# Two 512-column dummy matmuls ahead of each tile's decay matmuls in an mLSTM recurrence

### What does this kernel compute?

```python
log_D = where(causal, fg_mat + ig[..., None, :], neg_inf)   # S x S per batch and head
m = max(log_D, axis=-1)
D = exp(log_D - m)
scores = einsum('bhid,bhjd->bhij', q, k) / sqrt(DH)
C = scores * D
n = maximum(abs(C.sum(-1)), exp(-m))
h = einsum('bhij,bhjd->bhid', C, v) / (n + eps)
```

### What was edited?

Ahead of each tile's first decay matmul TensorE issues two matmuls of zeros, 128 x 128 by 128 x 512 in bf16, into the bank that the decay matmuls then overwrite (the first of them has `start=True`).

```diff
                             b, j = t // TPB, t % TPB
                             if t >= 2:
                                 e.wait_ge(d_ready, t - 1)
+                            keep_warm(e, t % 2, 2)
                             rows = slice(32 * b, 32 * b + 32)
                             dm, st = bank[t % 2], bank[2 + t % 2]
                             e.matmul(dm[:, :], ones_r[rows, :], mh_own[rows, j, :, :], start=True, stop=False)
```

### What does the profiler show before the change?

How to read it: one execution, slowest core, us unless ns; L and a number is a source line. 1 busy time by engine, 2 the same in 40 slices (tenths; PEclk the granted TensorE clock), 3 DMA queues, 4 the chain that set the end, 5 groups by cost and what they waited for, 6 DMA issues and landing times. The chain is left out here.

```text
span 663.2 us, 9140 instructions
## 1 busy us (share of the span) xinstructions
PE 474.0 (71%) x2810; PEld 372.4 (56%) x2810; DVE 441.8 (67%) x1303; ACT 219.6 (33%) x474; POOL 302.8 (46%) x383
## 2 busy tenths in 40 slices
PE   6999999894192369999975999999978888400000
PEld 2678766563062136666644988998967788400000
DVE  6587566347689933455571688988767776867556
ACT  1356442110361153232132555555634444200000
POOL 2405336302777057777163500000577774277774
PEclk8899999657596755555567999999988998855555
DMA  8997000000111001111014999666767875222221
GB/s 292 384 388 263 1 1 1 0 1 8 52 47 52 0 32 52 52 51 53 16 41 150 409 397 350 210 192 189 229 207 218 227 223 176 100 61 60 55 60 44
DMA packets 46094, 88.60 MB, mean 134 GB/s; under 512 B 7136, under 2 KB 11488, under 8 KB 46048
## 3 DMA queue, kind: packets, MB, share of 16 engines
q1 hardware_dynamic: 37280, 69.22, 30.0%
q0 software_dynamic: 8192, 16.79, 9.1%
q10 hardware_dynamic: 576, 2.01, 0.9%
HBM read 40.81 MB, written 47.19 MB: 133 GB/s over the span
## 5 line engine op out<-in xcount | busy, mean ns | idle before, releaser
L1462 POOL DMA_INDIRECT yg<-sorted_y,slot_row x128 | 129.1, 1009 | 150.5 <-DMA sorted_y<-ysb 112.1
L132 POOL DMA_INDIRECT sorted_x<-Xn,slot_row x128 | 128.2, 1002 | 122.7 <-issue 37.5
L1515 PE MATMUL bank<-W,hid 128*128 128x128 f32 (+1 forms) x576 | 79.3, 282 | 2.8 <-DVE hid L1589 2.7
L1515 PEld LDWEIGHTS bank<-W,hid 128*128 128x128 f32 x576 | 72.6, 198 | 4.3 <-issue 4.1
L1535 ACT COPY xsT<-bank 128x512 f32<-128x512 f32 x72 | 42.3, 587 | 39.0 <-PE bank L1475 39.0
L1475 PE MATMUL bank<-Ai,xs 128*128 128x128 f32 x288 | 46.3, 286 | 10.0 <-DMA xs<-sorted_x 9.3
L1541 ACT ACTIVATE raw<-bank 128x512 f32<-128x512 f32 x72 | 43.1, 599 | 24.8 <-PE bank L1487 10.6
L1487 PE MATMUL bank<-xsT,W 128*128 128x128 f32 x320 | 45.1, 287 | 8.0 <-ACT xsT L1535 8.0
L1575 DVE TENSOR_TENSOR side<-Ai,border 128x512 f32<-128x512 f32 x72 | 49.6, 688 | 1.4 <-PEq L1259 0.4
L1589 DVE TENSOR_TENSOR hid<-raw,side 128x512 f32<-128x512 f32 x40 | 27.7, 692 | 31.4 <-PE bank L1515 16.2
L1487 PEld LDWEIGHTS bank<-xsT,W 128*128 128x128 f32 x320 | 41.5, 203 | 8.5 <-ACT xsT L1535 8.5
(11 more groups left out here) (301 smaller groups left out, 978.5 us busy)
## 6 DMA issues: line engine op xcount, KB each, us to landing
sorted_x<-zeros SPq DMA_DIRECT2D x2, 9216.0 KB, 39.5
xs<-sorted_x SPq DMA_DIRECT2D x72, 256.0 KB, 4.1
sorted_y<-ysb SPq DMA_DIRECT2D x72, 256.0 KB, 3.4
W<-in_experts SPq DMA_DIRECT2D x20, 512.0 KB, 6.9
sorted_x<-Xn,slot_row POOLq DMA_INDIRECT x128, 2.2
yg<-sorted_y,slot_row POOLq DMA_INDIRECT x128, 2.6
X<-in_x SPq DMA_DIRECT2D x4, 256.0 KB, 7.0
out<-X SPq DMA_DIRECT2D x16, 64.0 KB
```

What stands on the lines that cost most here:

```text
L132: e.indirect_dma_start(out=xs_dram[t // TPH][:, :], out_offset=bass.IndirectOffsetOnAxis(ap=slot_row[:, t, k:k + 1], axis=0), in_=Xn[:, t, ...
L1462: e.indirect_dma_start(out=yg[:, t % YG, k, :], out_offset=None, in_=ys_dram[h][:, :], in_offset=bass.IndirectOffsetOnAxis(ap=slot_row[:, ...
L1515: last = e.matmul(bank[5 + gr % 2][:, P * j:P * j + P], hid[:, gr % 2, j, :], weights, start=True, stop=True)
```

### How long did it take before?

| | before |
|---|---|
| median of 3 runs | 670.66 us (667.6 to 673.18) |
| the profiled execution's own time | 665.04 us |
| its span | 663.2 us |
| TensorE busy, matmuls | 474.0 us (71%) |
| VectorE busy | 441.8 us (67%) |
| ScalarE busy | 219.6 us (33%) |
| GpSimd busy | 302.8 us (46%) |
| mean granted TensorE clock | 0.769 |

### Faster or slower?

Run time went up by 2.3%.

| | before | after |
|---|---|---|
| median of 4 runs | 669.13 us (665.29 to 673.18) | 684.08 us (682.96 to 687.28) |
| the profiled execution's own time | 665.04 us | 682.96 us |
| its span | 663.2 us | 681.0 us |
| TensorE busy, matmuls | 474.0 us | 490.0 us |
| mean granted clock | 0.769 | 0.760 |

The kernel became slower: the ratio is 1.023, with a 95% interval of 1.0157 to 1.0304, that is 15 us at the medians and 10.5 to 20.3 us by the interval. That it is slower is clear of noise; whether by over 2% is not. Ratios and their intervals leave out executions over 1.5% above the fastest of the same kernel.

What follows compares the result with a forecast made beforehand. The prediction took TensorE to bound the recurrence at a clock of 0.50. Of sixteen dummy pairs at perhaps 0.86 us, 15 add about 12.9 us: 670.66 + 12.9 = 683.6 us; predicted 683.5 us, range 657 to 688.

Steps and rivals of the forecast that it cites:

- TensorE as the bound: In the recurrence, TensorE has no gap: busy 20.00 of 20 us, against DVE 8.67 and ACT 6.88.
- The price per pair: Two dummies per recurrence tile cost about 0.8 us by the mask matmul's 0.40 us, with weight loads perhaps 0.86 us.
- The first pair hides, 15 count: First tile's score matmul waits 0.79 us for qb, hiding one pair; the other 15 add about 12.9 us.
- Everything behind is shifted by the barrier that ends the stage: The next stage's barrier releases after the recurrence's last work, DVE's at 331.76 + 0.17 us, so later work shifts whole.
- The clock stays low with two dummies: Recurrence clock stays at 0.50, as 32-row decay and 33-column matmuls remain; a rise less likely than not.
- the other side: Dummies lift the recurrence clock to 2.4 GHz, tile about 4 us, kernel 657 us; faster by over 1% given 0.28.

### Why was the prediction right?

The main cause of the measured outcome: in the recurrence TensorE was full at a granted clock of 0.50 (1.2 GHz), and two dummies per tile neither lifted that clock nor found a gap to run in. Each tile grew by their streaming time, from 5.98 to 6.83 us, and the stage by 12.79 us; the kernel went from 669.13 to 684.08 us, and the 12.79 us lie inside the 10.5 to 20.3 us of the interval of that difference.

- **TensorE as the bound: right.** It was busy 20.00 of 20 us in the middle of the stage while VectorE had 8.67, and the two dummies of each tile went onto its time.
- **The price per pair (0.86 us forecast, 0.85 measured): right in size, one part of it by luck.** The prediction added twice 0.40 us, the time after which a matmul of as many columns is followed by the next, and 0.06 us for the weight loads. That the price is one of columns was shown by halving them: with two dummies of 256 columns, and as many weight loads, the tile grew by 0.43 us instead of 0.85 and the stage by 6.40 us instead of 12.79. That leaves nothing for weight loads; the columns alone cost the 0.85 us.
- **The first pair hides, 15 count (12.9 us forecast, 12.79 measured): right.** The first tile's score matmul waits for the queries; from the stage's first matmul to it took 2.52 us before and 2.51 after. By the prediction's own numbers the wait of 0.79 us was 0.07 us short of hiding a pair of 0.86; no such rest was seen.
- **Everything behind is shifted by the barrier that ends the stage: right.** The part behind it changed by 1.35 us, and GpSimd's wait at it grew by 12.57 us. The 14.67 us of that wait before the change were misread by a little: they run to GpSimd's next scatter at 333.15 us, 1.2 us past the end of VectorE's work. The forecast of 683.5 us does not use them.
- **The clock stays low with two dummies: right, but the reason given for it is only half shown.** The prediction named two kinds of matmuls that would go on holding the clock down, the decay matmuls of 32 rows and the 33-column ones (the weighted scores times the values). The first was shown: when the decay matmuls were made 128 rows high with the same columns, the clock went from 0.50 to 1.00, without any dummy (641.92 us) and with the two (635.74 us). The 33-column matmuls stood unchanged in both, so they alone did not keep the clock down. Nor did the two kinds together rule out a rise: with six dummies per tile both stood unchanged, and the clock went to 1.00 (645.94 us). Nothing in the rows of the kernel before tells two dummies from six, so that two were too few was a judgement that came true. The Trainium skill, page "TensorE: Matmul & The Clock Gate", section "What's actually happening", has a clock that is throttled by default and released by activity; the rise with six dummies agrees (0.50 at 236 to 240 us, 1.00 at 260 to 280 us). The level cannot be read from the busy share of the records, which was 20.00 of 20 us at 0.50 and at 1.00 alike.
- **The time of the other side was mis-sized.** The prediction had it that, if the clock rose, the tile would take about 4 us and the stage would end when the records of GpSimd's scatters end, at 318.5 us, 13.4 us earlier than before, which gave 657 us. When the clock did rise, with the 128-row matmuls, a tile took 2.7 to 3.6 us, and the barrier opened about 66.4 us after the stage's first matmul, at 301.0 us in one profile, while GpSimd's scatters ran on across it with 0.30 us between them. The step that failed is the one that took the end of GpSimd's records for the time at which GpSimd reaches the barrier. With the 128-row matmuls and the two dummies the stage fell by 29.4 us, from 95.6 to 66.2 us, and the kernel to 635.7 us, some 21 us below the price given for that side, 16 of them in the stage. With six dummies, where the 32 rows stayed, the stage fell by 18.7 us, also by more than 13.4.

What then holds the barrier is GpSimd, by elimination: with the 128-row matmuls VectorE stood idle at it for 9.7 us (with the two dummies) and 12.0 us (without), TensorE for 11.4 and 13.6 us, ScalarE for longer still, and only GpSimd had work of the stage left. The stage was equally long (66.2 and 66.6 us), and the barrier opened beside the same scatter in both, the 53rd of the 64 by the records, so it fits that it waits until GpSimd has issued the last one, 12 ahead of its records. It was not tested by taking scatters away. With six dummies the others were later, VectorE until 310.64 us, and the barrier opened 0.6 us behind it. Where between two and six dummies the clock turns was not tried either, nor whether the 33-column matmuls matter.

### What carries over to other kernels?

Dummy matmuls on an engine that is already full cost their columns at the low clock unless they lift it: here two per tile made the stage 12.8 us longer and six made it 18.7 us shorter. Before adding any, look for real matmuls that use few rows: raising them to full height with zeros adds no columns, and here it doubled the clock without any dummy and took the stage from 95.6 to 66.6 us, and the kernel from a median of 668.4 to 641.9 us in its one run. When an engine is made faster, look up which other one the next barrier then waits for, and do not take the end of that engine's records for the time at which it reaches the barrier.

### What did the runs show of the hardware?

- TensorE can be full by the records for some 90 us and stay at a granted clock of 0.50. With two matmuls per tile at 128 rows in place of 32, at the same number of columns, the same stage ran, without any dummy, at 1.00 from 245 us on.
- Doubling the clock halves TensorE's tile nearly exactly: with the two dummies it took 6.83 us at 0.50 and, with the decay matmuls of 128 rows, 3.33 us at 1.00; the 512-column bf16 mask matmul is followed by the next after 0.40 us at 0.50 and after 0.23 us at 1.00.
- GpSimd's records of indirect DMAs run on past a barrier that the other engines wait at: with the 128-row matmuls and the dummies it opened at 301.02 us, when 52 of the stage's 64 scatters had begun by the records, and scatters stood 1.26 us apart before and after it without a pause.
